# Three of five vectors of the first head group rotated on VectorE, the other two on GpSimd

## The edit

`rotate_0` on VectorE handles only the first three vectors of the group (two queries and the key; the weight columns are reordered so that they are adjacent to each other); GpSimd rotates the other two queries when `rotate_0` is done, before its own rotation 1. VectorE builds all cosine and sine tables, of which GpSimd built two. The first two projections of group 2 go to score banks, among the first maxima, and those of the slots move forward by one and two places; the transposes of group 1 move from slots 6 to 8 to slots 7 to 9. On VectorE the sum of squares of group 1 goes behind the first six maxima, and maxima 6 to 13 go ahead of the statistics of x. The cosine products of rotation 2 move from GpSimd to VectorE, in slots 7 and 8. The filler products are 6, 3 and 5 instead of 10, 2, 3 and 6.

```diff
-GROUP_0 = {0: [("proj", 2, 1)], 1: [("proj", 2, 2)], 2: [("proj", 2, 3)], 3: [("proj", 3, 0)], 4: [("proj", 3, 1)],
-           5: [("proj", 3, 2)], 6: [("maxrow", 0, 1), ("turn", 1, 0)], 7: [("proj", 3, 3), ("turn", 1, 1)],
-           8: [("turn", 1, 2)], 9: [("xn_turn", 1)], 10: [("lora", 0)], 11: [("lora", 1)], 13: [("turn", 2, 0)],
+GROUP_0 = {0: [("proj", 2, 2)], 1: [("proj", 2, 3)], 2: [("proj", 3, 0)], 3: [("proj", 3, 1)], 4: [("proj", 3, 2)],
+           5: [("proj", 3, 3)], 6: [("maxrow", 0, 1)], 7: [("turn", 1, 0)], 8: [("turn", 1, 1)],
+           9: [("turn", 1, 2)], 10: [("xn_turn", 1), ("lora", 0)], 11: [("lora", 1)], 13: [("turn", 2, 0)],
...
-               5: [(0, 14), (0, 15)], 8: [(1, 0), (1, 1)], 9: [(1, 2)], 10: [(1, 3)], 11: [(1, 4), (1, 5)],
+               5: [(0, 14), (0, 15)], 9: [(1, 0), (1, 1)], 10: [(1, 2), (1, 3)], 11: [(1, 4), (1, 5)],
...
 # GpSimd, after the powers of rotate_0
+            pool.wait_ge(rotated_ready, 1)
+            pair = rotated[0][:, :, SECOND]
+            nc.gpsimd.tensor_tensor(pair, raw[0][:, :, SECOND], cos_w[:, :, SECOND], ALU.mult).then_inc(early_pair_step, 1)
+            for s in range(2):
+                nc.gpsimd.tensor_tensor(halves(crossed[:])[:, :, 0:2, s, :], halves(raw[0][:])[:, :, 0:2, 1 - s, :],
+                                        halves(sin_w[:])[:, :, 0:2, s, :], ALU.mult).then_inc(early_pair_step, 1)
+            pool.wait_ge(early_pair_step, 3)
+            nc.gpsimd.tensor_tensor(pair, pair, crossed[:, :, SECOND], ALU.add).then_inc(early_pair_step, 1)
+            early_power(2, second_cells, early_pair_step)
+            pool.wait_ge(early_pair_step, 5)
...
+            nc.gpsimd.tensor_tensor(pair4, pair4, pair_rs.unsqueeze(3).to_broadcast([P, NT, 2, DH]),
+                                    ALU.mult).then_inc(early_pair_ready, 1)
...
 # GpSimd, rotate(m)
+                if m == 2:
+                    nc.gpsimd.tensor_tensor(sum_eps[:], ss[parity][:], rms_eps[:], ALU.add).then_inc(pool_step, 2)
+                else:
+                    nc.gpsimd.tensor_tensor(sum_eps[:], ss[parity][:], rms_eps[:], ALU.add).then_inc(pool_step, 1)
+                    nc.gpsimd.tensor_tensor(dst[:], r[:], cos_w[:], ALU.mult).then_inc(pool_step, 1)
...
 # TensorE, the start
-            pe.wait_ge(w_lo_ready, 3)
-            project(early["proj", 2, 0], 2, 0)
-            keep_busy(10, score_ps[0][:])
+            keep_busy(6, score_ps[0][:])
             for j in (1, 0):
                 turn_heads(early["turn", 0, j], 0, 0, j)
-            for t in range(NT):
-                last = nc.tensor.transpose(pv_ps[1][:, t * P:(t + 1) * P], rotated[0][:, t, P:2 * P], ident[:])
-            last.then_inc(early_turn_full, 1)
-            keep_busy(2, score_ps[0][:])
-            for s in range(NT):
-                first_max_tile(s)
-            keep_busy(3, score_ps[0][:])
+            pe.wait_ge(w_lo_ready, 3)
+            project_to(score_ps[0], 2, 0).then_inc(early_proj_full, 1)
+            first_max_tile(0)
+            first_max_tile(1)
+            project_to(score_ps[1], 2, 1).then_inc(early_proj_full, 1)
+            first_max_tile(2)
+            first_max_tile(3)
+            keep_busy(3, pv_ps[1][:])
             first_max_row(0)
             first_max_tile(4)
             first_max_tile(5)
-            keep_busy(6, score_ps[1][:])
+            pe.wait_ge(early_pair_ready, 1)
+            for t in range(NT):
+                last = nc.tensor.transpose(pv_ps[1][:, t * P:(t + 1) * P], rotated[0][:, t, SECOND], ident[:])
+            last.then_inc(early_turn_full, 1)
+            pe.wait_ge(first_row_read, 1)
+            keep_busy(5, pv_ps[0][:])
...
 # VectorE
+            build_table(nc.vector, 0, 0)
+            build_table(nc.vector, 1, 0)
             split_xn(0, full(dve, early["xn_turn", 0])[:])
-            dve.wait_ge(tab_in, 16 * 2)
-            for c in range(2):
-                build_table(nc.vector, 1, c)
+            build_table(nc.vector, 0, 1)
+            build_table(nc.vector, 1, 1)
             split_w(1)
-            split_w(2)
             rotate_0()
-            sum_squares(1, 1)
-            split_w(3)
...
             reduce_max(0, 4)
             reduce_max(0, 5)
-            x_stats(1)
-            x_aggregate(1).then_inc(ln_agg, 1)
-            reduce_max(0, 6)
-            reduce_max(0, 7)
+            sum_squares(1, 1)
+            for s in range(6, 12):
+                reduce_max(0, s)
...
+                if s in (7, 8):
+                    dve.wait_ge(ss_ready, 2)
+                    for t in (2 * s - 14, 2 * s - 13):
+                        nc.vector.tensor_tensor(rotated[0][:, t, :], raw[0][:, t, :], cos_w[:, t, :],
+                                                ALU.mult).then_inc(cos_done, 1)
```

More of the change, by code:

```diff
@@ L51 @@
 MAX_TWICE_1 = (5, 6, 7)
-MAX_HI = 3
-GROUP_0 = {0: [("proj", 2, 1)], 1: [("proj", 2, 2)], 2: [("proj", 2, 3)], 3: [("proj", 3, 0)], 4: [("proj", 3, 1)],
-           5: [("proj", 3, 2)], 6: [("maxrow", 0, 1), ("turn", 1, 0)], 7: [("proj", 3, 3), ("turn", 1, 1)],
-           8: [("turn", 1, 2)], 9: [("xn_turn", 1)], 10: [("lora", 0)], 11: [("lora", 1)], 13: [("turn", 2, 0)],
+MAX_HI = 4
+GROUP_0 = {0: [("proj", 2, 2)], 1: [("proj", 2, 3)], 2: [("proj", 3, 0)], 3: [("proj", 3, 1)], 4: [("proj", 3, 2)],
+           5: [("proj", 3, 3)], 6: [("maxrow", 0, 1)], 7: [("turn", 1, 0)], 8: [("turn", 1, 1)],
+           9: [("turn", 1, 2)], 10: [("xn_turn", 1), ("lora", 0)], 11: [("lora", 1)], 13: [("turn", 2, 0)],
            14: [("maxrow", 1, 0), ("turn", 2, 1)], 15: [("turn", 2, 2)]}
 GROUP_0_MAX = {0: [(0, 6), (0, 7)], 2: [(0, 8), (0, 9)], 3: [(0, 10), (0, 11)], 4: [(0, 12), (0, 13)],
-               5: [(0, 14), (0, 15)], 8: [(1, 0), (1, 1)], 9: [(1, 2)], 10: [(1, 3)], 11: [(1, 4), (1, 5)],
+               5: [(0, 14), (0, 15)], 9: [(1, 0), (1, 1)], 10: [(1, 2), (1, 3)], 11: [(1, 4), (1, 5)],
                12: [(1, 6), (1, 7)], 13: [(1, 8)], 14: [(1, 9), (1, 10)], 15: [(1, 11), (1, 12)]}
@@ L219, in attention_ffn @@
         deq = sem("deq")
+        cos_done = sem("cos_done")
         h0_ready = sem("h0_ready")
@@ L231, in attention_ffn @@
         early_rms = sem("early_rms")
+        early_pair_step = sem("early_pair_step")
+        early_pair_ready = sem("early_pair_ready")
+        early_proj_full = sem("early_proj_full")
+        early_proj_read = sem("early_proj_read")
         early_turn_full = sem("early_turn_full")
@@ L281, in attention_ffn @@
         EARLY = [("xn_turn", 0)] + [("proj", g, t) for g in range(2) for t in range(NT)]
-        EARLY += [("proj", 2, 0), ("turn", 0, 1), ("turn", 0, 0)]
+        EARLY += [("turn", 0, 1), ("turn", 0, 0)]
         EARLY += [use for s in range(SLOTS) for use in GROUP_0.get(s, [])]
@@ L332, in attention_ffn @@
         ALL = slice(None)
+        FIRST, SECOND = slice(P, NQK), slice(0, P)
+        NF = NV - 2
+        second_cells = slice(NT * NF, NT * NV)
         block = ctx.enter_context(nc.Block())
@@ L377, in _ @@
             copy_hi(0, 0)
+            place_first(0, max_first[:])
             copy_hi(0, 1)
-            place_first(0, max_first[:])
             place_first(1, max_row[0][0:NT, :])
@@ L443, in _, with early_power @@
             layernorm_power(1, 1, slice(0, NT))
-            pool.wait_ge(tab_in, 16 * 2)
-            pool.wait_ge(xn_tok_ready, 1)
-            for c in range(2):
-                build_table(nc.gpsimd, 0, c)
-            for part in range(2):
-                cells = slice(part * 2 * NV, (part + 1) * 2 * NV)
+            def early_power(part, cells, done):
                 pool.wait_ge(early_half, part + 1)
                 nc.gpsimd.tensor_tensor(early_rs[:, cells], early_sum_eps[:, cells], minus_half[:, cells],
-                                        ALU.pow).then_inc(early_rms, 1)
+                                        ALU.pow).then_inc(done, 1)
+            for part in range(2):
+                early_power(part, slice(part * 2 * NF, (part + 1) * 2 * NF), early_rms)
             pool.wait_ge(tables_set, 4)
+            for t in (NT - 2, NT - 1):
+                read(pool, early["proj", 0, t])
+            pool.wait_ge(rotated_ready, 1)
[8 more added lines that the diff above has]
+            pool.wait_ge(early_pair_step, 5)
+            pair4 = pair.rearrange("p t (j d) -> p t j d", d=DH)
+            pair_rs = early_rs[:, second_cells].rearrange("p (t j) -> p t j", j=2)
+            nc.gpsimd.tensor_tensor(pair4, pair4, pair_rs.unsqueeze(3).to_broadcast([P, NT, 2, DH]),
+                                    ALU.mult).then_inc(early_pair_ready, 1)
             def rotate(m, last_two, parity, squares_done=False):
@@ L467, in rotate @@
                 pool.wait_ge(ss_ready, m)
-                nc.gpsimd.tensor_tensor(sum_eps[:], ss[parity][:], rms_eps[:], ALU.add).then_inc(pool_step, 1)
-                nc.gpsimd.tensor_tensor(dst[:], r[:], cos_w[:], ALU.mult).then_inc(pool_step, 1)
+                if m == 2:
```

(87 more changed lines are left out.)

## What the kernel has to compute

```python
xn = _layernorm(x, axis=-1)
x = x + attn(xn) + ffn(xn)
...
q = (inputs @ Wq.T).reshape(b, l, H, DH)     # H = 16
k = (inputs @ Wk.T).reshape(b, l, KV, DH)    # KV = 4
v = (inputs @ Wv.T).reshape(b, l, KV, DH)
q = _rms_norm(q, q_norm_w)
k = _rms_norm(k, k_norm_w)
q = q * cos + _rotate_half(q) * sin          # token 0 is not rotated; k likewise
scores = jnp.einsum('bhqd,bhkd->bhqk', q, k)
attn = jax.nn.softmax(scores, axis=-1)
out = jnp.einsum('bhqk,bhkd->bhqd', attn, v)
return out @ Wo.T
```

## Baseline

| stretch, us | TensorE busy | VectorE busy | ScalarE busy | GpSimd busy | granted clock |
|---|---|---|---|---|---|
| 0 to 15 | 5.93 | 10.48 | 7.26 | 6.88 | 1.00 |
| 15 to 30 | 12.27 | 13.91 | 8.18 | 11.72 | 0.97 |
| 30 to 40 | 10.00 | 8.07 | 7.02 | 9.69 | 0.88 |
| 40 to 50 | 9.47 | 4.60 | 6.05 | 9.92 | 1.00 |
| 50 to 60 | 10.00 | 8.30 | 6.12 | 9.92 | 1.00 |
| 60 to 70 | 9.33 | 8.11 | 6.77 | 9.84 | 1.00 |
| 70 to 85 | 14.55 | 13.83 | 8.66 | 2.89 | 1.00 |
| whole span | 545.5 | 382.5 | 323.5 | 284.2 | 0.996 |

### Profiler output for the unedited kernel

The page is one execution under the profiler, slowest core; times in us unless marked ns, Lnnn a source line. Parts: engine busy times, 40 slices in busy tenths (PEclk is TensorE's granted clock), DMA queues, the critical chain, the costliest instruction groups (busy, mean ns, idle before and its releaser), DMA issues.

```text
span 562.1 us, 9765 instructions
## 1 busy us (share of the span) xinstructions
PE 545.5 (97%) x3708; PEld 490.1 (87%) x3708; DVE 382.5 (68%) x780; ACT 323.5 (58%) x624; POOL 284.2 (51%) x172
## 2 busy tenths in 40 slices
PE   3799999999999999999999999999999999999998
PEld 2567889898999989899899989999899998889897
DVE  6985897677766776766666677666667766665423
ACT  4657557576575737557554755757465564636341
POOL 4799918648093562918457390845729093000000
PEclk9989999999999999999999999999999999999999
DMA  7021210100010000100001000100001010010000
GB/s 210 19 59 39 57 37 2 21 20 19 20 37 21 3 19 20 39 21 13 17 11 39 20 20 20 20 25 15 20 19 39 20 21 17 3 39 1 21 1 19
DMA packets 11166, 15.25 MB, mean 27 GB/s; under 512 B 1424, under 2 KB 8368, under 8 KB 11120
## 3 DMA queue, kind: packets, MB, share of 16 engines
q1 hardware_dynamic: 11120, 14.63, 11.3%
HBM read 5.05 MB, written 1.05 MB: 11 GB/s over the span
## 4 chain that ended last, share of the span: by engine, by line
PE 93%; DVE 3%; ACT 2%; issue 1%; DMA 0%; POOL 0%; DVEq 0%; POOLq 0%
PE pv_ps L782 37%; PE score_ps L768 11%; PE score_ps L769 10%; PE max_ps L723 10%; PE scratch_ps L696 8%; PE scratch_ps L702 2%; PE scratch_ps L899 2%; PE scratch_ps L910 2%; PE scratch_ps L704 2%; PE scratch_ps L703 2%; PE scratch_ps L803 1%; PE scratch_ps L804 1%; PE scratch_ps L805 1%; PE max_ps L731 1%; PE score_ps L811 1%
## 5 line engine op out<-in xcount | busy, mean ns | idle before, releaser
L782 PEld LDWEIGHTS pv_ps<-v_one,probs 128*128 128x128 f32 x2016 | 264.0, 191 | 22.2 <-issue 1.3
L782 PE MATMUL pv_ps<-v_one,probs 128*128 128x65 f32 x2016 | 252.5, 268 | 0.0
L1021 DVE TENSOR_REDUCE neg_max<-max_ps 128x1 f32<-128x512 f32 x256 | 173.1, 685 | 70.6 <-PE max_ps L723 64.8
L558 ACT ACTIVATE probs<-score_ps 128x512 f32<-128x512 f32 x256 | 152.3, 595 | 118.8 <-PE score_ps L769 114.9
L768 PE MATMUL score_ps<-q_split,k_hi 128*128 128x512 f32 x256 | 121.0, 472 | 0.0
L769 PE MATMUL score_ps<-q_hi,k_lo 65*128 65x512 f32 x256 | 101.3, 396 | 0.0
L723 PE MATMUL max_ps<-k_hi,q_split 128*128 128x512 f32 x237 | 94.4, 401 | 0.9 <-DVE neg_max L1021 0.8
L463 POOL TENSOR_TENSOR rotated<-raw 128x1280 f32<-128x1280 f32 x12 | 28.3, 2361 | 108.5 <-ACT v_one L524 108.5
L1014 DVE TENSOR_TENSOR q_split<-scratch_ps,q_hi 64x512 fp32r<-64x512 f32 x62 | 42.7, 689 | 19.8 <-ACT q_hi L538 19.3
L723 PEld LDWEIGHTS max_ps<-k_hi,q_split 128*128 128x128 f32 x237 | 44.7, 190 | 12.1 <-DVE neg_max L1021 2.3
L471 POOL TENSOR_TENSOR rms_rs<-sum_eps,minus_half 128x20 f32<-128x20 f32 x15 | 53.2, 3544 | 1.2
(11 more groups left out here) (136 smaller groups left out, 667.6 us busy)
## 6 DMA issues: line engine op xcount, KB each, us to landing
q_split<-q_hi SPq DMA_DIRECT2D x32, 256.0 KB, 3.0
out_tok<-x SPq DMA_DIRECT2D x5, 256.0 KB, 3.3
out<-out_tok SPq DMA_DIRECT2D x3, 256.0 KB, 3.6
xn_t<-w_proj SPq DMA_DIRECT2D x1, 576.0 KB, 5.9
h<-x SPq DMA_DIRECT2D x2, 256.0 KB, 3.2
o_tok<-wo SPq DMA_DIRECT2D x1, 512.0 KB, 3.4
q_hi<-max_row SPq DMA_DIRECT2D x31, 4.0 KB
o_tok<-qweights SPq DMA_DIRECT2D x1, 384.0 KB, 5.3
```

What stands on the lines that cost most here:

```text
L558: nc.scalar.activation(probs[s // NT % 2][:, s % NT, :], score_ps[s % 2][:], ACT.Exp).then_inc(exp_done, 1)
L782: last = nc.tensor.matmul(pv_ps[hd % 2][:, c * 65:(c + 1) * 65], probs[hd % 2][:, kc, c * P:(c + 1) * P], v_one[slot][:, kc, :], start=(kc ...
L1021: nc.vector.tensor_reduce(neg_max[slot][:, s:s + 1], max_ps[s % 2][:], AX.X, ALU.max, negate=True).then_inc(max_done, 1)
```

## Expected

TensorE (97% busy) was taken as the bound, starting late. It alone could gain 3 to 4.3 us, GpSimd's later rotations limiting this to net 2.5 of 563.3: 560.8 us, 8 in 10 between 559.4 and 562.9.

## Measured

New time over old: 1.0118, so slower.

The changed kernel takes 570.78 us (median of 4 runs, 569.6 to 571.81) against 563.8 us before (4 runs, 563.2 to 565.44): a ratio of 1.0118, 95% interval 1.0084 to 1.0153. It is slower by about 7 us. The executions of one kernel differ with TensorE's mean granted clock: beside the experiments the kernel before took about 563.3 us at a clock of 1.000, 565.4 us at 0.994, 568.8 to 569.6 us at 0.985 to 0.987, and 572.2 to 572.7 us in four of 39 executions at 0.978 or 0.979, which the ratios leave out. The changed kernel's four runs had 0.978 to 0.985.

A forecast was written before the change was run, and what follows sets the result against it.

The forecast's parts named there:

- The start, 3 us earlier: Kernel start: VectorE's shorter rotation ends near 18.6 us, transposes start at about 19.4, 3.0 us earlier; first score near 28.4.
- TensorE alone would gain 3 to 4.3 us: Start and slots together: earlier transposes, one projection and a short scratch-bank wait less would gain TensorE 3 to 4.3 us.
- GpSimd gives back 1 us and caps the gain at 2.4 us: GpSimd's rotations: rotation 3 ends near 72.4 instead of 71.44 us; TensorE's shift there can hardly pass 2.4 us.
- the net gain of 2.5 us: Whole kernel: what remains of TensorE's gain after GpSimd's part, 2.5 us of 563.3.
- Inside the slots a short wait for a scratch bank would go: Inside the slots: one projection (about 0.55 us) and a short scratch-bank wait go, within TensorE's 3 to 4.3 us.
- The strongest way to slower, a late GpSimd with 565.3 us: GpSimd's rotation 3 ends near 77 us, TensorE stalls 2 us past its old place: 565.3 us; slower had chance 0.08.

## Afterwards

### Why the prediction was wrong

The prediction was 560.8 us, by a shorter start of which GpSimd would give part back; measured were 570.78 us against 563.8. The main cause of the loss is TensorE's clock. In slots 9 and 10 of the first batch TensorE came to stand idle in three waits (0.65, 0.59 and 2.58 us); as the second ended, at about 49.6 us, its granted clock fell from 1.00 to 0.50 (2.4 to 1.2 GHz), and it stayed there until 70 us, while TensorE, from 54 us on, was the bound engine. With nothing changed but products whose results nobody reads in these waits, the clock of the profiled execution stayed at 1.00 there, its second batch began 7.07 us earlier, and the kernel took 564.91 us (ten executions), 0.9993 of the time before (0.9954 to 1.0032). The times of single executions say the same: at a mean clock of 0.985 the changed kernel took 569.6 us and the kernel before 569.63, at 0.978 they took 571.7 and 572.34, and none of the changed kernel's eight executions had more than 0.985.

Point by point:

- *The start, 3 us earlier: right in the profiled execution, and a little small.* VectorE's rotation was put to end near 18.6 us and ended at 18.41; the transposes at 19.4, and were at 19.24; the first score tile at 28.4, and was at 27.58, against 31.45 before. Part of the difference is the clock again: the kernel before ran at 0.50 from 29.1 to 32.5 us, around its first score tile, and the changed one at 1.00. In a variant with the same start (the low-rank products a slot later) one execution ran at 0.50 from 25.0 to 31.8 us, and its first score tile came only at 31.22.
- *TensorE alone would gain 3 to 4.3 us: about right until slot 6, where the lead was 4.39 us.* At slot 9 it was 6.62, but some of that is only order, since group 1's last transposes and first two maxima now come behind that point.
- *GpSimd gives back 1 us and caps the gain at 2.4 us: its times came out near, its part did not.* Its rotation 1 began at 25.82 us (put at 25.4), it waited 0.82 us for the sum of squares (put at 1), and it ended rotation 3 at 72.88 (put at 72.4). The nearness is partly luck: the two extra vectors took 7.24 us and not 6.4, and 6.4 us from 18.6 would give 25.0, not 25.4; the net gain of 2.5 us also stands 0.1 above its own cap. But TensorE came for rotation 3 only at 80.58 us, so the cap was never reached. With the waits filled it came at 73.49, 0.74 us behind the end of rotation 3; whether the cap would bind without the waits no run shows.
- *Inside the slots a short wait for a scratch bank would go, and no new one was put in the sum: the step that failed.* (A scratch bank is one of two buffers for the results of TensorE's side work.) The transposes of group 1 went to slots with more room, but what followed was not laid against the other engines' orders, and TensorE got 3.82 us of new waits. Three things met in slots 7 to 10. ScalarE's normalisation of x (1.65 us) now ran ahead of its rounding of the transposed queries, which slot 9's maxima need, where it had run behind it. VectorE's first two cosine products ran while GpSimd read its own operands and took 2.74 us, against 0.89 us for the other two. And the transposes of x and the low-rank products (`lora` in the diff) both wanted a scratch bank in slot 10, behind VectorE's maxima and its splits, the subtractions that read the transposed vectors out of the bank. Moving the low-rank products alone left 569.98 us, moving the cosine products back alone 569.84 us, with waits and a fall of the clock in both. Moving all three (the cosine products to behind the last split) brought slot 11 to 51.28 us, where the changed kernel had 58.22 and the one before 56.93, and the kernel to 564.62 us; in its profiled execution, the slowest of ten with 567.26 us, the clock fell at 53.1 us instead. So neither of those two moves alone was enough, and all three were; whether two would do, or ScalarE's alone, was not run.
- *The clock was in no term of the sum: the part of that step which cost most.* The prediction priced every wait at its own length. Waits of 3.82 us together cost those and 7.07 us more. The rows of the kernel before held the warning, a clock of 0.88 from 30 to 40 us after a start full of gaps.
- *The strongest way to slower, a late GpSimd with 565.3 us, was the wrong way:* slower came by another engine's order and by the clock.

How the sum closes, in the profiled executions: the kernel with filled waits is 6.77 us ahead at slot 9 (the changed one 6.62); from there to slot 11 it needs 10.92 us where the one before needs 5.28, so 1.1 us of lead is left (its second batch begins at 67.81, against 68.92); the fallen clock takes 7.07, and the changed kernel's second batch begins 5.96 us late, which is the difference of the spans, 6.0 us. Of the 5.64 us more, about 1.3 are the transposes and maxima that now come behind slot 9, and most of the rest are the waits. The lead of 1.1 us is no measurable gain: it is read against an execution that had its own low clock from 29.1 to 32.5 us, and the kernel before has executions of 563.2 us at a clock of 1.000, as the changed one with filled waits has at 0.999.

The Trainium skill, "TensorE: Matmul & The Clock Gate", section "What's actually happening", tells of two clock states, with the low one as the default that activity lifts. The traces agree with the two states: stretches show 0.50 or 1.00, others only where a change falls inside. That activity lifts the low state soon they bear out only in part: in the kernel before the low clock of 29.1 us was lifted at 32.5, with TensorE busy all the time by the rows, but in the changed kernel the rows show TensorE just as busy from 54 to 70 us at 0.50. The Trainium skill, "SBUF — State Buffer", section "Who interferes with whom", says that a two-input product of VectorE with both inputs in SBUF contends with GpSimd's reads. The trace agrees, with the 2.74 us above, against 0.89 us beside GpSimd's power of 128x20; GpSimd's pair of passes beside the 2.74 us took 3.56 us, and 3.06 us in the kernel where the products ran later.

### What to carry to other kernels

When work is moved to an earlier or later slot, lay the order of every engine that releases it beside the new place; a piece that used to run behind the releasing work and now runs ahead of it is a new wait, even if no engine is near full. Price an idle stretch of the bound engine not by its length alone: look at the granted clock by stretch, and ask what the work behind it costs at half speed. Filling a wait with products that nobody reads is a cheap test: it leaves the ends of the waits where they were and asks only for the clock. Look at every execution's mean clock with it, since one profiled execution need not stand for the others.

### What the runs showed of the hardware

The low clock lasted far longer than the idle time around its fall: in the changed kernel, with 3.82 us of waits, from about 49.6 to 70.1 us, in its repeat from 50.0 to 73.9 us. In the kernel with the waits of slots 9 and 10 taken out it fell at about 53.1 us, as a wait of 0.95 us began and behind eleven us that the rows show fully busy, and came back at 70.2. In the kernel before, gaps of 0.53 us near 47 us and 0.67 us near 64 us left it at 1.00, and its one low spell went from 29.1 to 32.5 us only. So neither the length of one gap nor the busy share of the rows tells whether it falls, or how soon it comes back. That products in the waits kept it up is shown for the profiled execution, and for five of ten by a mean clock of 0.999; what else decides it is open.

The clock row does not show everything. At the start of the changed kernel it reads 1.00, but one and the same kind of product took 0.52 us until about 15 us and 0.34 us behind it (timeline), as if the clock had been low at first; TensorE had begun these products at 10.24 us:

```profile
14.30 0.52 PE L747 MATMUL scratch_ps<-w_hi,xn_lo 128*128 128x384 f32 x1
...
15.62 0.34 PE L747 MATMUL scratch_ps<-w_hi,xn_lo 128*128 128x384 f32 x1
```

Mean clock and time go together also without any change of the program: the kernel before took 563.2 us at 1.000, 565.4 us at 0.994 and 569 us at 0.987.
